# Gated graph convolution: the weights stand in TensorE, 512 edges stream, and the loop runs on without a drain

**Profiler page.** The page is one execution under the profiler, slowest core; times in us unless marked ns, Lnnn a source line. Parts: engine busy times, 40 slices in busy tenths (PEclk is TensorE's granted clock), DMA queues, the critical chain, the costliest instruction groups (busy, mean ns, idle before and its releaser), DMA issues. The chain is left out here.

```text
span 7673.3 us, 98876 instructions
## 1 busy us (share of the span) xinstructions
PE 3709.7 (48%) x23546; PEld 2982.6 (39%) x23547; DVE 5112.3 (67%) x8964; ACT 2376.8 (31%) x3645; POOL 3978.2 (52%) x4305
## 2 busy tenths in 40 slices
PE   6777767400028863666643232223496232222496
PEld 2677767400017863565541000001495000000495
DVE  4656655597831114667654799997676799998575
ACT  5444444211912213566541122211221221221121
POOL 3777777400020006777751677775250577776261
PEclk9555555555559986777775555555795555555796
DMA  8777777795727863334334888886563788887462
GB/s 318 199 206 213 208 212 213 215 246 189 278 27 265 267 214 100 125 117 140 119 89 70 224 213 214 214 214 165 114 142 82 215 214 215 212 214 182 106 141 54
DMA packets 1531967, 1374.85 MB, mean 179 GB/s; under 512 B 1286109, under 2 KB 1333843, under 8 KB 1518946
## 3 DMA queue, kind: packets, MB, share of 16 engines
q1 hardware_dynamic: 954978, 721.31, 31.3%
q0 software_dynamic: 174752, 462.75, 23.7%
q10 hardware_dynamic: 402144, 189.78, 8.9%
HBM read 1005.11 MB, written 367.27 MB: 179 GB/s over the span
## 5 line engine op out<-in xcount | busy, mean ns | idle before, releaser
L2344 POOL DMA_INDIRECT rows_p<-node_rows,stage_i x1728 | 1635.2, 946 | 755.7 <-issue 505.8
L2375 PE MATMUL psZ<-parts_r,hot_t 126*128 x1728 | 629.4, 468 | 1584.1 <-DVE lz L2439 1462.7
L259 POOL DMA_INDIRECT rows_s<-hpx,stage_i x784 | 978.1, 1248 | 272.2 <-issue 249.4
L2375 PEld LDWEIGHTS psZ<-parts_r,hot_t 126*128 126x128 bf16 x1728 | 180.0, 104 | 2034.4 <-issue 2013.7
L259 POOL DMA_INDIRECT both<-table,stage_i x784 | 742.1, 947 | 263.9 <-issue 239.2
L735 PE MATMUL psP<-window,pair_hot 128*128 x3136 | 711.0, 421 | 311.1 <-ACT pair_hot L757 221.9
L2432 DVE TENSOR_TENSOR psZ<-psZ,rows_p 128x660 f32<-128x660 f32 x864 | 724.6, 846 | 205.4 <-PE psZ L2375 93.6
L735 PEld LDWEIGHTS psP<-window,pair_hot 128*128 128x128 f32 x3136 | 682.1, 329 | 343.2 <-issue 343.1
L804 DVE SCALAR_TENSOR_TENSOR pair_run<-pair_run,same_c,psP 128x64 f32<-128x64 f32 x1568 | 440.1, 281 | 492.4 <-PE psP L735 430.9
L2400 ACT ACTIVATE near<-locs,third 126x1536 bf16<-126x1536 bf16 x144 | 226.8, 1575 | 1667.6 <-DMA locs<-loc_rows 1667.5
L2439 DVE SCALAR_TENSOR_TENSOR lz<-psZ,att 128x660 f32<-128x660 f32 x864 | 722.2, 836 | 2.5
(11 more groups left out here) (523 smaller groups left out, 7563.9 us busy)
## 6 DMA issues: line engine op xcount, KB each, us to landing
tile<-adj SPq DMA_DIRECT2D x168, 781.2 KB, 5.3
x_src<-rows_p SPq DMA_DIRECT2D x288, 192.0 KB, 3.7
xs<-x_src SPq DMA_DIRECT2D x432, 128.0 KB, 3.1
locs<-loc_rows SPq DMA_DIRECT2D x144, 378.0 KB
hpx<-stage ACTq DMA_DIRECT2D x25, 2048.0 KB, 7.1
window<-hpx SPq DMA_DIRECT2D x196, 256.0 KB
dst_runs<-pair_run SPq DMA_DIRECT2D x28, 1792.0 KB, 7.3
eaT<-in_ea SPq DMA_DIRECT2D x28, 1792.0 KB, 7.0
```

What stands on the lines that cost most here:

```text
L259: pool.indirect_dma_start(buf[:, k, j, 0:width] if width == buf.shape[3] else buf[:, k, j, D:2 * D], None, table, bass.IndirectOffsetOnAxi ...
L2344: pool.indirect_dma_start(rows[:, k, j, :], None, g.node_rows, bass.IndirectOffsetOnAxis(stage[:, k, j:j + 1], 0)).then_inc(got[k], 16)
L2375: last = pe.matmul(psZ[:, n % 4, j, 0:ZH], hot[:, k, col * CE:(col + 1) * CE], parts[:, bass.ds(at[col], 1), :].rearrange("p o c -> p (o c)"),
```

**Starting point.**

| what | before |
|---|---|
| measured, median of 3 runs (lowest to highest) | 7673.26 us (7660.56 to 7676.85) |
| profiled execution, its own time / span in the trace | 7674.82 us / 7673.3 us |
| busy over the whole span: PE, DVE, ACT, POOL | 48%, 67%, 31%, 52% |
| gathers of this stage (L259, both<-table), 784 | 742.1 us busy, 263.9 us idle before them, from 2927.8 to 3937.9 us |
| DVE in this stage: spreading scans L1141; the two factors L1954 and L1956; multiply L1934; sums L1174 | 313.4; 82.8 and 82.9; 121.3; 112.9 us busy |
| ACT in this stage: Abs L1889, Exp L1891, Ln L1893; copy L1883; gate Exp L1897; run L1189 | 116.2, 123.5, 123.5; 114.0; 79.5; 97.4 us busy |

**Reference program.**

```python
def _L2_gnn_ref(x, edge_index, edge_attr, W_f, b_f, W_s, b_s):
    src, dst = (edge_index[0], edge_index[1])
    z = jnp.concatenate([x[dst], x[src], edge_attr], axis=-1)      # 64 + 64 + 128
    gate = jax.nn.sigmoid(z @ W_f + b_f)
    core = jax.nn.softplus(z @ W_s + b_s)
    msg = gate * core
    agg = jax.ops.segment_sum(msg, dst, num_segments=x.shape[0])
    return jax.nn.relu(x + agg)
```

**Patch.** The product is turned round. `w1` and `w2` are the stationary operands and the 512 edges of a group stream past them, so that one group takes two fp32 matmuls of 512 columns in place of eight of 128, and `psZ` holds outputs on partitions (0 to 63 the gate, 64 to 127 the core) and edges along the row. The half of the weights and of the bias that makes the core is negated; with softplus(z) = -(min(-z,0) - log(1+exp(-|z|))) both factors take the same one DVE operation over 512 elements. TensorE then transposes the result back (`psO`, 4 transposes a group), ScalarE takes the Exp of the gate half, and the multiply carries the factor -1. `psZ` and `la` have two buffers instead of four. The bias row is 128 wide instead of 512, and the pipeline isn't emptied at the end of a turn: the last groups of a turn are finished in the next. The gathers, the spreading of x[dst] and the sums are as before.

```diff
-        b3, ones3 = s.sb("b3", [P, G * 2 * D], bf16), s.sb("ones3", [P, P], bf16)
-        row = s.sb("bias_row", [1, G * 2 * D])
+        b3, ones3 = s.sb("b3", [P, 2 * D], bf16), s.sb("ones3", [P, G * P], bf16)
+        row = s.sb("bias_row", [1, 2 * D])
...
-                for j in range(G):
-                    lo = j * 2 * D
-                    sp.dma_start(row[0:1, lo:lo + D], a["bf"].rearrange("(o n) -> o n", o=1)).then_inc(b_in, 16)
-                    sp.dma_start(row[0:1, lo + D:lo + 2 * D], a["bs"].rearrange("(o n) -> o n", o=1)).then_inc(b_in, 16)
-                sp.wait_ge(b_in, G * 32)
+                sp.dma_start(row[0:1, 0:D], a["bf"].rearrange("(o n) -> o n", o=1)).then_inc(b_in, 16)
+                sp.dma_start(row[0:1, D:2 * D], a["bs"].rearrange("(o n) -> o n", o=1)).then_inc(b_in, 16)
+
+            @block.vector
+            def _(v):
+                v.wait_ge(b_in, 32)
+                v.tensor_scalar(row[0:1, D:2 * D], row[0:1, D:2 * D], -1.0, None, ALU.mult).then_inc(flipped, 1)
+                v.wait_ge(flipped, 1)
...
-        la = s.sb("la", [P, 4, G, 2 * D])
-        gate, core = s.sb("gate", [P, 4, G, D]), s.ps("core", [P, 2, G, D])
+        la = s.sb("la", [P, 2, G, P])
+        gate = s.sb("gate", [P, 2, G, D])
...
-        psB, psZ = s.ps("psB", [P, 2, G, P]), s.ps("psZ", [P, 4, G, P])
+        psB, psZ, psO = s.ps("psB", [P, 2, G, P]), s.ps("psZ", [P, 2, G, P]), s.ps("psO", [P, 2, G, 2 * D])
...
# TensorE
+                def product(i, q, first):
+                    k, m = place(q)
+                    if m == 0:
+                        pe.wait_ge(loaded_e[k], i * 16 + 16)
+                    pe.wait_ge(both_out, upto(i, q) + 2)
+                    if not (first and q < 2):
+                        pe.wait_ge(low, upto(i, q) - 1)
+                    out = psZ[:, q % 2].rearrange("p j e -> p (j e)")
+                    pe.matmul(out, b3[:, :], ones3[:, :], start=True, stop=False, skip_group_check=True)
+                    pe.matmul(out, w1[:, :], bothT[:, q % 2].rearrange("p j e -> p (j e)"), start=False, stop=False,
+                              skip_group_check=True)
+                    pe.matmul(out, w2[:, :], eaT[:, k, m * G:(m + 1) * G, :].rearrange("p j e -> p (j e)"), start=False, stop=True,
+                              skip_group_check=True).then_inc(made, 1)
+
+                def turn_back(i, q, first):
+                    pe.wait_ge(low, upto(i, q) + 1)
+                    if not (first and q < 2):
+                        pe.wait_ge(multiplied, upto(i, q) - 2)
+                    for j in range(G):
+                        last = pe.transpose(psO[:, q % 2, j, :], la[:, q % 2, j, :], g.ident[:, :])
+                    last.then_inc(back, 1)
+
+                def turn(i, first, last):
+                    for n in range(NT2 + (2 if last else 0)):
+                        if n < NT2:
+                            turn_rows(i, n)
+                        if (n >= 1 or not first) and n - 1 < NT2:
+                            product(i, n - 1, first)
+                        if n >= 2 or not first:
+                            turn_back(i, n - 2, first)
...
# ScalarE
-                            act.wait_ge(low, grp(i, 0, q) + 1)
-                            act.activation(gate[:, q % 4], gate[:, q % 4], ACT.Exp).then_inc(sig, 1)
+                            act.wait_ge(back, upto(i, q))
+                            if not (first and q < 2):
+                                act.wait_ge(multiplied, upto(i, q) - 2)
+                            act.activation(gate[:, q % 2], psO[:, q % 2, :, 0:D], ACT.Exp).then_inc(sig, 1)
...
# VectorE
-                    v.tensor_tensor(sums.msg[:, k, :, m * G:(m + 1) * G].rearrange("p c g -> p g c"), core[:, q % 2], gate[:, q % 4],
-                                    ALU.mult).then_inc(multiplied, 1)
+                    v.scalar_tensor_tensor(sums.msg[:, k, :, m * G:(m + 1) * G].rearrange("p c g -> p g c"), psO[:, q % 2, :, D:2 * D],
+                                           -1.0, gate[:, q % 2], ALU.mult, ALU.mult).then_inc(multiplied, 1)
...
-                            v.scalar_tensor_tensor(gate[:, q % 4], psZ[:, q % 4, :, 0:D], 0.0, la[:, q % 4, :, 0:D],
-                                                   ALU.min, ALU.subtract)
-                            v.scalar_tensor_tensor(core[:, q % 2], psZ[:, q % 4, :, D:2 * D], 0.0, la[:, q % 4, :, D:2 * D],
-                                                   ALU.max, ALU.add).then_inc(low, 1)
+                            v.scalar_tensor_tensor(la[:, q % 2], psZ[:, q % 2], 0.0, la[:, q % 2],
+                                                   ALU.min, ALU.subtract).then_inc(low, 1)
```

More of the change, by code:

```diff
@@ L1743, in gated_convolution @@
     NG = K // G
+    NT2 = 2 * NG
+    LAST = NCH // 2 - 1
     SPR = 4
@@ L1746, in gated_convolution @@
         w1, w2 = s.sb("w1", [2 * D, 2 * D]), s.sb("w2", [DE, 2 * D])
-        b3, ones3 = s.sb("b3", [P, G * 2 * D], bf16), s.sb("ones3", [P, P], bf16)
-        row = s.sb("bias_row", [1, G * 2 * D])
-        b_in = s.sem("b_in")
+        b3, ones3 = s.sb("b3", [P, 2 * D], bf16), s.sb("ones3", [P, G * P], bf16)
+        row = s.sb("bias_row", [1, 2 * D])
+        b_in, flipped = s.sem("b_in"), s.sem("b_flipped")
         with nc.Block() as block:
@@ L1771, in gated_convolution @@
         got = [s.pool_sem(g, k) for k in range(2)]
[L1772 to L1776, removed]
+        dve_c, pool_c, staged, w_in, negated = (s.sem(n) for n in ("dve_c", "pool_c", "staged", "w_in", "negated"))
+        turned, both_out, made, logs, low, back, sig, chained, multiplied = (
+            s.sem(n) for n in ("turned", "both_out", "made", "logs", "low", "back", "sig", "chained", "multiplied"))
+        grp = lambda i, k, n: i * NT2 + (k * NG + n + 1)
+        upto = lambda i, q: i * NT2 + (q + 1)
+        ahead = NT2
+        place = lambda q: divmod(q % NT2, NG)
         with nc.Block() as block:
@@ L1809, in _ @@
                 load_starts(0, 0)
-                with sp.Fori(0, NCH // 2 - 1) as i:
+                with sp.Fori(0, LAST) as i:
                     turn(i, False)
-                turn(NCH // 2 - 1, True)
+                turn(LAST, True)
             @block.gpsimd
@@ L1827, in _ @@
                 pe.sem_inc(made, ahead)
[L1828 to L1858, removed]
@@ new lines, in _, with turn_rows @@
+                pe.wait_ge(negated, 2)
+                def turn_rows(i, n):
+                    k, m = place(n)
+                    if m == 0:
+                        pe.wait_ge(spread[k], i + 2)
+                        pe.wait_ge(got[k], i * (16 * K) + 16 * K)
+                    pe.wait_ge(both_out, upto(i, n))
+                    for j in range(G):
+                        last = pe.transpose(psB[:, n % 2, j, :], both[:, k, m * G + j, :], g.ident[:, :])
+                    last.then_inc(turned, 1)
@@ L1860, in _ @@
+                turn(0, True, False)
+                with pe.Fori(1, LAST) as i:
+                    turn(i, False, False)
+                turn(LAST, False, True)
             @block.scalar
@@ L1867, in _, with turn @@
                 act.sem_inc(sums.stored[1], 16)
-                def turn(i, first):
-                    for n in range(2 * NG + 2):
-                        if n == 4 and not first:
+                def turn(i, first, last):
+                    for n in range(NT2 + (2 if last else 0)):
+                        if n == 5 and not first:
                             sums.turn(act, i - 1, 1)
@@ L1879, in turn @@
                             act.sem_inc(sums.free[1], 1)
-                        if n < 2 * NG:
-                            act.wait_ge(turned, grp(i, 0, n) + ahead)
-                            act.wait_ge(made, grp(i, 0, n) + (ahead - 2))
+                        if n < NT2:
+                            act.wait_ge(turned, upto(i, n) + ahead)
+                            act.wait_ge(made, upto(i, n) + (ahead - 2))
                             act.activation(bothT[:, n % 2], psB[:, n % 2], ACT.Copy).then_inc(both_out, 1)
[L1884 to L1893, removed]
@@ L1894, in turn @@
-                        if n >= 2:
-                            q = n - 2
-                            act.wait_ge(low, grp(i, 0, q) + 1)
-                            act.activation(gate[:, q % 4], gate[:, q % 4], ACT.Exp).then_inc(sig, 1)
[L1899 to L1903, removed]
+                        q = n - 1
+                        if (q >= 0 or not first) and q < NT2:
+                            act.wait_ge(made, upto(i, q) + ahead)
+                            if not (first and q < 2):
+                                act.wait_ge(back, upto(i, q) - 2)
+                            act.activation(la[:, q % 2], psZ[:, q % 2], ACT.Abs).then_inc(chained, 1)
+                            act.wait_ge(chained, i * (2 * NT2) + (2 * q + 1))
```

(59 more changed lines are left out.)

**After the run.** The kernel needs nearly the same time, 0.24% more.

| what | before | after |
|---|---|---|
| median of all timed runs (lowest to highest) | 7676.0 us, 25 runs (7660.6 to 7684.5) | 7690.6 us, 24 runs (7674.8 to 7718.1) |
| ratio after / before, 95% interval | | 1.0024 (1.0016 to 1.0032) |
| profiled execution, own time / span | 7674.8 / 7673.3 us | 7675.8 / 7674.0 us |

The kernel became slower by 0.24% by the ratio, some 18 us; the two medians differ by 14.6 us. The prediction was 7,673 us with a range to 7,688.

A forecast was written before the change was run, and what follows sets the result against it. The prediction took GpSimd's gathers to bound the stage, unchanged by the edit. Some 3 us saved at the start and 2 to 5 us added at the end sum to about zero: 7,673 us, between 7,661 and 7,688.

The forecast's parts named there:

- The bound: GpSimd's 784 gathers, 1,006 us with their issue, 35.9 us a chunk, set the stage while last transposes come in time.
- two exposed ends: Stage's start, saving some 3 us, and its end behind the last gather, adding 2 to 5 us; sum about zero.
- the setup: Start of the stage: six bias transfers fewer and a row of 128 instead of 512 save some 3 us.
- the tail: Behind the last gather: seven groups pay four more transposes each, 0.5 to 1 us, adding 2 to 5 us.
- the price of the change in slack: Before GpSimd reuses a chunk's buffer: return transposes, 1.06 us a group, eat 6 to 7 of about 9 us.
- The way to slower that the prediction named: Return transposes and two psZ buffers keep TensorE at low clock with DVE, 41 us a chunk, 7,750 us; slower 11%.

**Why the prediction was wrong.**

**The main cause.** The loop without a drain is what made the kernel slower. A turn works two chunks, and its first half runs from the first to the seventh group of transposes. Without the drain, the last groups of the old turn are finished after TensorE has taken up the next chunk's rows, and with them the scan of the sums, which started 17.9 us into the new turn in place of 1.2. TensorE also reaches the new chunk before its edge attributes are there. The first half of a turn grew from 22.3 to 31.2 us. The slack of GpSimd's gathers, from the end of a chunk's last transposes to the index copy of the chunk that reuses its buffer, fell from 8.1 us to 2.9 on average and to 0.2 at least, so some gathers wait and the tail behind the last gather is longer. With the drain put back alone, and all else of the change kept, the half took 21.3 us and the kernel ran at 1.0000 (0.9991 to 1.0009) of the time before, against 1.0023 to 1.0028 for the change as it was.

**The bound was named rightly.** The prediction said that the 784 gathers, 1,006 us with their issue time, set the stage, that DVE's savings lie beside them, and that they stay the bound only while the last transposes of a chunk come in time. All three were right, and the third names the condition that the change then broke. DVE's two factor operations of 0.42 us each became one of 0.69 us, its busy time over the gathers fell from 682.3 to 657.6 us (2928 to 3940 us), and no time came of it.

**Of the two exposed ends, the setup was right and the tail too small.** In the setup some 3 us were forecast from the shorter bias row and fewer transfers; GpSimd's first wait fell from 16.8 to 14.1 us, and the way from the load of the row of starts to the first gather by 2.7 us. For the tail 2 to 5 us were forecast, from seven groups of 0.5 to 1 us each, which would be 3.5 to 7. It grew by 2.1, 5.7 and 7.6 us in three traces of the changed kernel, and by 1.8 with the drain put back.

**The step that failed was the price of the change in slack.** The prediction saw about 9 us of slack and charged it only with the return transposes, 1.06 us more a group at the low clock, 6 to 7 us in all and less where the clock is up. It put the drain among the savings that "lie beside" the gathers. Both terms were off. The return transposes cost less: with the drain back and the transposes kept, the halves of a turn changed by -1.0 and +2.5 us, and the slack fell only from 8.1 to 7.0 us on average (6.8 to 3.8 at least). The drain's removal, which had no price in the sum, took the slack on from 7.0 to 2.9 us. The drained part had run in a gap that was free: before the change TensorE had finished its products at 3251.9 us and waited 5.8 us for the gathered rows. Without the drain, the old groups stand behind the new chunk's rows in TensorE's program, even where those rows are late: in one turn of the changed kernel it stood 6.34 us for them with the old turn's last product (the third line, at 3401.22) still to come. The columns are start, duration, engine, line and [idle before <-releaser]:

```profile
3393.38 0.60 PE L1866 MATMUL psO<-ident,la 128*128 128x128 f32 x4
3400.32 1.11 PE L1844 MATMUL psB<-ident,both 128*128 128x128 f32 x4 [6.34 <-DMA both<-table,stage_i]
3401.22 0.64 PE L1855 MATMUL psZ<-ones,b 128*128 128x512 bf16 x1
```

Over the stage TensorE's idle time ahead of the transposes of gathered rows, the first wait left out, fell from 163.2 to 28.3 us. A pipeline that looks better filled had traded idle time ahead of a landing for work behind it, on the side from which the slack is counted.

**Late loads carry much of it.** In the changed kernel TensorE waited 40.1 us in all for attributes (13.1 before) and DVE 42.7 for starts (5.8 before). With the loads issued ahead of the store of the sums, both waits vanished, the first half fell to 28.2 us, 3.0 of the 8.9 us by which it had grown, the slack rose to 5.6 us on average and 2.8 at least, and the kernel took 1.0004 (0.9995 to 1.0013) of the time before. So either repair gives back most of the loss, since all that is needed is a few microseconds of slack. The Trainium skill, page "DMA: Bandwidth & Descriptors", section "Anatomy of one DMA — SWDGE (gpsimd) path", says in general terms that the DMA engines don't wait on semaphores and that any such wait happens on the issuing sequencer before dispatch. The trace agrees for SyncE, which issues these loads: the attributes went out at 3250.82 us, 4.6 us behind the issue of the store of the sums (3246.22), since the wait for that store stands ahead of them in SyncE's program.

**The wait itself was a symptom.** When the gathers waited group by group instead of for the whole chunk, they were back at 1011.7 us, but the tail grew to 46.8 us (39.6 before the change) and the ratio stayed at 1.0025 (1.0015 to 1.0034). The engines behind the gathers had themselves become as slow as the gathers. The gathers of two chunks take some 72 us (1,011 us over 14 turns); in one trace of the changed kernel the last four full turns took 75 us each, with 0.2 to 1.3 us of slack.

**The way to slower that the prediction named** was TensorE at the low clock in lockstep with DVE, 41 us a chunk and 7,750 us. Over the stage that isn't what happened: the granted clock rose, from 0.78 to 0.83, and the second half of a turn was hardly longer (26.1 to 27.0 us). TensorE did come to wait for DVE, 195.5 us in all ahead of the return transposes, but with the drain put back it still waited 183.7 us there, and the kernel lost nothing. The end of it, gathers waiting for the last transposes, was right; the cause and the size were not.

**What stays open.** The stage is 6, 9 and 16 us longer in three traces of the changed kernel, and the ratios stand for some 18 to 21 us. The first of these traces is of an execution 15 us under its median, so its stage may show less than the usual loss, but that the whole loss is in the stage wasn't shown. That part of it lies elsewhere isn't excluded: a stage ahead of the changed one took 568 to 582 us in the three traces of the changed kernel, 559 and 576 in two of the kernel before, and 553 to 556 in the three edited kernels, though the one whose gathers wait group by group was still slow, at 1.0025. That putting the drain back removes the loss rests on the timed runs and doesn't depend on this. How much of the slack the two buffers and the return transposes take, each alone, wasn't tried, nor was the kernel before with nothing but its drain removed, so the loss is shown only for the drain's removal together with them.

**What to carry to other kernels.**

Where one engine feeds the rest and is the bound, write the slack of its buffers down as a number, from the last reader's end to the next writer's start, and charge a change with all that it moves behind the landing: leftovers of the last turn, and loads that wait for them in an in-order queue. Removing a drain is no gain if the drain ran while everybody waited for the feeder anyway; finish old work ahead of the wait for new data. If removing a wait doesn't shorten the kernel, look at what made its releaser late.

**What the runs showed of the hardware that was not expected.**

- Streaming 512 columns past standing weights saved TensorE no time in fp32. At the high clock (granted 1.00) one such product went from 3191.88 us to the next at 3192.74, 0.86 us, and two of them take 1.72; the eight products of 128 columns had taken 1.78 (eight steps of 0.22, also at 1.00). Only the weight loads fell, from 567.0 to 379.2 us busy over the gathers; TensorE's own busy time rose from 608.5 to 658.4 us, with the return transposes.
- Rows gathered by the last of 28 indirect DMAs were taken up by TensorE 1.8 us after its end with the loads early, and 4.5 us after it in the kernel before (means of the turns' first chunks), where the 1.8 MB attribute load went out 1.3 us before that end. In the turns' second chunks of the kernel before, with no such load near, it was 1.6 us. That the load slows the landing is argued from this alone.
- A stage that the change doesn't touch scatters a good deal: from the load of the first adjacency tile to the write of the node table it took 576.1 and 559.0 us in two traces of the kernel before, 553.3 to 556.3 in the three edited kernels, and 581.6, 567.8 and 574.0 in three traces of the changed kernel. A difference of 15 us between two single executions is thus no evidence on a change of 0.2%. The stretch of the gathers is steadier: 1010.9 to 1012.2 us in the four traces with slack, 1016.8 to 1023.1 in the three of the changed kernel.
